# A graph network's edge sweep on TensorE: full 128x128 matmuls, grouped by kind

**Profiler page.** One profiled execution on the slowest core, in us unless ns is written; L12 is line 12 of the kernel. 1 busy time (PEld: TensorE's weight loads), 2 busy tenths in 40 slices (PEclk: granted clock), 3 DMA queues, 4 the chain that ended last, 5 costly groups with the idle time before them and its releaser, 6 DMA issues. The chain is left out here.

```text
span 4925.0 us, 98764 instructions
## 1 busy us (share of the span) xinstructions
PE 3931.5 (80%) x18986; PEld 3003.8 (61%) x18986; DVE 2839.2 (58%) x11392; ACT 1246.3 (25%) x2978; POOL 3166.4 (64%) x3345
## 2 busy tenths in 40 slices
PE   4999999999996677777777777777776777777774
PEld 3666666666664566666666566666665666666663
DVE  5555555555556655555555555555554555555555
ACT  2444444444443211111111111111112111111113
POOL 1655555555551577777775677777774777777773
PEclk8666666666666777777776677767777677667776
DMA  4322222222222222222222222222222222222222
GB/s 135 82 70 73 72 72 72 72 72 72 72 72 35 77 56 56 56 56 56 56 56 51 68 56 56 57 56 56 56 56 62 58 56 56 56 57 56 56 56 76
DMA packets 357328, 313.43 MB, mean 64 GB/s; under 512 B 212384, under 2 KB 289198, under 8 KB 357294
## 3 DMA queue, kind: packets, MB, share of 16 engines
q0 software_dynamic: 106496, 218.32, 17.3%
q1 hardware_dynamic: 249122, 91.55, 7.6%
q10 hardware_dynamic: 1676, 3.20, 0.2%
HBM read 287.74 MB, written 24.83 MB: 63 GB/s over the span
## 5 line engine op out<-in xcount | busy, mean ns | idle before, releaser
L593 POOL DMA_INDIRECT rows<-h_tab,idx_stage x2496 | 2366.9, 948 | 985.5 <-issue 681.4
L1074 PE MATMUL bank<-arena,rows 128*128 128x128 f32 x4992 | 1201.4, 362 | 764.9 <-DMA rows<-h_tab,idx_stage 739.2
L1074 PEld LDWEIGHTS bank<-arena,rows 128*128 128x128 f32 x4992 | 891.9, 243 | 1003.4 <-DMA rows<-h_tab,idx_stage 924.3
L593 POOL DMA_INDIRECT rows<-q_tab,idx_stage x832 | 786.7, 946 | 700.5 <-ACT idx_stage L603 499.3
L1096 PE MATMUL bank<-arena,w_cur 128*128 128x128 f32 x4992 | 1133.1, 419 | 0.0
L1096 PEld LDWEIGHTS bank<-arena,w_cur 128*128 128x128 f32 x4992 | 1053.0, 321 | 9.2
L1162 DVE TENSOR_TENSOR acc<-acc,bank 128x16 f32 x2496 | 423.5, 170 | 852.0 <-PE bank L1096 601.1
L603 ACT CAST idx_stage<-src_c 128x4 int32 (+1 forms) x848 | 162.7, 193 | 2938.2 <-PE bank L1074 2691.9
L1143 DVE TENSOR_SCALAR arena<-iota_row,arena 128x128 f32<-128x128 f32 x2496 | 702.8, 359 | 22.8
L705 PE MATMUL bank<-arena,w2m 128*128 128x512 f32 x416 | 410.3, 1089 | 0.0
L677 PE MATMUL bank<-arena 128*128 128x16 f32 x1664 | 384.3, 308 | 0.0
(11 more groups left out here) (184 smaller groups left out, 3112.7 us busy)
## 6 DMA issues: line engine op xcount, KB each, us to landing
rows<-h_tab,idx_stage POOLq DMA_INDIRECT x2496
arena<-fac_tab SPq DMA_DIRECT2D x2496, 0.8 KB
arena<-reset_tab SPq DMA_DIRECT2D x104, 256.0 KB
arena<-p_tab SPq DMA_DIRECT2D x832, 12.0 KB
rows<-q_tab,idx_stage POOLq DMA_INDIRECT x832
arena<-rel_tab SPq DMA_DIRECT2D x208, 48.0 KB
arena<-rel_tab SPq DMA_DIRECT2D x624, 16.0 KB
h_tab<-arena SPq DMA_DIRECT2D x36, 256.0 KB, 2.3
```

The source lines that it names most:

```text
L593: pool.indirect_dma_start(rows[:, t, :], None, table, bass.IndirectOffsetOnAxis(ap=idx_stage[:, t:t + 1], axis=0)).then_inc(row_landed[t], 16)
L1074: last = nc.tensor.matmul(banks[c][:, t * P:(t + 1) * P], rows[:, slot * GROUP + t, :], onehot[:, c, t, :], start=(t == 0), stop=True, ski ...
```

**Old kernel.**

| | before |
|---|---|
| time, median of 3 runs | 4927.74 us (4926.69 to 4928.65) |
| span of the profiled execution | 4925.0 us |
| TensorE busy | 3931.5 us (80%) |
| VectorE busy | 2839.2 us (58%) |
| ScalarE busy | 1246.3 us (25%) |
| GpSimd busy | 3166.4 us (64%) |

**Computes.**

```python
x_i = x[dst]; x_j = x[src]
feat = concatenate([x_i, x_j - x_i], axis=-1)
h = mish(feat @ W1 + b1)
m = h @ W2 + b2
agg = segment_max(m, dst, num_segments=N)      # 0 where a node has no edge
# batch norm over the nodes, then x = layernorm(x + y)
# relational layers: agg = segment_sum((x @ W[type])[src] / count[type, dst], dst) + x @ root + bias
```

**Patch.**

`p_ring` (the P rows) and `hot` (the one-hot matrix) get all 128 partitions, of which 48 hold data and 80 are zero. The type matmul takes 128 columns of weights from a padded `select_pad`, and writes 128 output rows, of which the first 8 are read. The two fill matmuls become one, BIG times (selection - 1/128) summed over 128 rows, with the shifted selection written by one more ScalarE pass. The matmuls of a kind stand together: four picks and then four type matmuls, four row transposes and then four P matmuls.

```diff
@@ -569,15 +571,16 @@
         take = carve()
         rel_ring = take([SLOTS, GROUP * P], BF16, WINDOW * SPLIT)
         reset_ring = take([SLOTS, GROUP * P], BF16)
-        p_ring = take([SLOTS * GROUP, P], BF16, WINDOW * SPLIT)
-        hot = take([2, GROUP * P], BF16, WINDOW * SPLIT)
         zc = take([2, GROUP * P])
         er = take([2, GROUP * P])
         g_t = take([2, GROUP * P])
         scanned = take([2, GROUP * P])
         scanned_t = take([2, GROUP, P])
-        select = take([2, GROUP, 3, WINDOW], BF16)
+        PICK = 3 * WINDOW
+        select_pad = take([2, GROUP * PICK + P - WINDOW], BF16)
+        select = select_pad[:, :, 0:GROUP * PICK].rearrange("p b (t c n) -> p b t c n", t=GROUP, c=3)
         select_f = take([2, GROUP, WINDOW])
+        select_miss = take([2, GROUP, WINDOW], BF16)
         rel_flat = rel_tab.rearrange("t e -> (t e)")
         reset_flat = reset_tab.rearrange("t e -> (t e)")
 
@@ -630,7 +633,7 @@
                             sp.dma_start(rel_ring[:, k, :], rel_flat[None, bass.ds(s * (GROUP * P), GROUP * P)]
                                          .to_broadcast([WINDOW * SPLIT, GROUP * P])).then_inc(side_landed[k], 16)
                             for t, b in enumerate(tile_bases(SP, s)):
-                                sp.dma_start(p_ring[:, k * GROUP + t, :], p_tab[bass.ds(b * SPLIT, WINDOW * SPLIT), :]
+                                sp.dma_start(p_ring[0:WINDOW * SPLIT, k * GROUP + t, :], p_tab[bass.ds(b * SPLIT, WINDOW * SPLIT), :]
                                              ).then_inc(side_landed[k], 16)
                         if k % 2 == 0 and active(s, 2, GROUPS):
 
@@ -669,16 +672,16 @@
                             if later(j, 2):
                                 pe.wait_ge(merged, (j - 1) * (2 * GROUP))
                             best = banks[6 + b][:, 0:GROUP * WINDOW]
-                            nc.tensor.matmul(best.rearrange("p (t n) -> p t n", n=WINDOW), big_mat[:, :], select[:, b, :, 0, :],
-                                             start=True, stop=False, skip_group_check=True)
-                            nc.tensor.matmul(best, negbig_row[:, :], ones_bf[:, 0:GROUP * WINDOW], start=False,
-                                             stop=False, skip_group_check=True)
+                            nc.tensor.matmul(best.rearrange("p (t n) -> p t n", n=WINDOW), big_mat[:, :],
+                                             select_miss[:, b, :, :], start=True, stop=False, skip_group_check=True)
                             for t in range(GROUP):
                                 nc.tensor.matmul(best[:, t * WINDOW:(t + 1) * WINDOW], scanned_t[:, b, t, :],
                                                  select_f[:, b, t, :], start=False, stop=True, skip_group_check=True)
+                            for t in range(GROUP):
+                                types = t * PICK + 2 * WINDOW
                                 last = nc.tensor.matmul(
-                                    banks[6 + b][0:R, (GROUP + t) * WINDOW:(GROUP + t + 1) * WINDOW],
-                                    select[:, b, t, 2, 0:R], select[:, b, t, 1, :], start=False, stop=True,
+                                    banks[6 + b][:, (GROUP + t) * WINDOW:(GROUP + t + 1) * WINDOW],
+                                    select_pad[:, b, types:types + P], select[:, b, t, 1, :], start=False, stop=True,
                                     skip_group_check=True)
                             last.then_inc(window_done, 1)
                         if active(s, 1, GROUPS):
@@ -740,11 +744,15 @@
                         if active(s, 5, GROUPS):
                             j = s - 5
                             act.wait_ge(select_ready, j + 1)
-                            nc.scalar.copy(select_f[:, c, :, :], select[:, c, :, 0, :]).then_inc(spread_ready, 1)
+                            nc.scalar.copy(select_f[:, c, :, :], select[:, c, :, 0, :])
+                            nc.scalar.activation(select_miss[:, c, :, :], select[:, c, :, 0, :], ACT.Identity,
+                                                 bias=miss_bias[:, :]).then_inc(spread_ready, 1)
                     run_steps(act, step, GROUPS, 5, SLOTS)
 
                 @block.vector
                 def _(dve):
+                    nc.vector.memset(select_pad[:, :, GROUP * PICK:], 0.0)
+
                     def step(s, k):
                         b, c = k % 2, (k + 1) % 2
                         if active(s, 2, GROUPS):
@@ -777,7 +785,7 @@
                             side_here(dve, s, k)
                             if later(s, 2):
                                 dve.wait_ge(z_done, s - 1)
-                            nc.vector.tensor_scalar(hot[:, b, :], rel_ring[:, k, :], iota_split[0:WINDOW * SPLIT, :], None,
+                            nc.vector.tensor_scalar(hot[0:WINDOW * SPLIT, b, :], rel_ring[:, k, :], iota_split[0:WINDOW * SPLIT, :], None,
                                                     ALU.is_equal).then_inc(hot_ready, 1)
                         if active(s, 5, GROUPS):
                             j = s - 5
```

More of the change, by code:

```diff
@@ L132, in build_gnn @@
         big_mat = sb("big_mat", [P, P], BF16)
-        negbig_row = sb("negbig_row", [1, P], BF16)
-        ones_bf = sb("ones_bf", [1, P], BF16)
+        p_ring = sb("p_ring", [P, SLOTS * GROUP, P], BF16)
+        hot = sb("hot", [P, 2, GROUP * P], BF16)
+        miss_bias = sb("miss_bias", [P, 1])
         ones_row = sb("ones_row", [1, P])
@@ L286, in _ @@
                 pool.memset(ones_row[:, :], 1.0)
-                pool.memset(ones_bf[:, :], 1.0)
-                pool.memset(negbig_row[:, :], -BIG)
                 pool.memset(big_mat[:, :], BIG)
+                pool.memset(miss_bias[:, :], -1.0 / P)
+                pool.memset(hot[:, :, :], 0.0)
+                pool.memset(p_ring[:, :, :], 0.0)
                 pool.memset(shift[:, :], 0.0)
```

**After the run.** The kernel now needs 7.2% less time.

The kernel takes 4574.14 us (median of 4 runs, 4573.01 to 4579.57) against 4928.19 us before (4 runs): ratio 0.9284, 95% interval 0.9271 to 0.9297, or 354 us less. All of it is in the changed sweep: its last merge begins at 1542.05 us of the span before and at 1186.96 us after, 355 us earlier, and the two spans (4925.0 and 4571.5 us) differ by 353.5 us.

A forecast was written before the change was run, and what follows sets the result against it. The prediction took TensorE to bound the first layer's edge sweep, with GpSimd's gathers as floor. Savings of 0.16 + 0.42 + 0.4 = 1.0 us a group, times 208, gave 205 us, plus 25 us for the clock: 4700 us, range 4565 to 4865.

The forecast's parts named there:

- TensorE bounds the sweep: First layer's edge sweep, 208 groups: TensorE busy in every microsecond, 6.82 us a group; its savings count until another engine limits.
- GpSimd's gathers are the floor: Edge sweep: four gathers of 0.95 us with 0.30 us of issue behind each make 5.0 us a group.
- The predicted ceiling of the gain: Edge sweep: with GpSimd's gathers as floor, at most 1.8 x 208 = 375 us can come off.
- The pair of transpose and P: Block of row transposes and P matmuls: 0.42 us a pair becomes 0.21 + 0.10 us, 0.42 us less a group.
- The window block: Block of pick and type matmuls, 1.76 us, hardly more than its weight loads explain: an estimated 0.4 us less a group.
- Type weights of 128 columns instead of 8: Type matmuls in the edge sweep: wider weight loads cost something, counted inside the estimates for the blocks.
- the slower case: Edge sweep: alternating shapes cost nothing, wider type loads add 0.27 us a group against 0.16 saved; 4950 us, chance 0.07.
- One fill matmul less: Fill in each group of the edge sweep: dropping one matmul saves 0.16 us, its start to the next one.
- The clock adds 25 us: TensorE in the edge sweep: denser work may keep the granted clock, 0.69 before, high longer; 25 us more saved.
- The ScalarE pass: Edge sweep: one more small ScalarE pass of about 0.25 us a group, off the path.
- the sum of TensorE's terms: Edge sweep: 0.16 + 0.42 + 0.4 = 1.0 us a group, times 208 is 205 us.

**Why the prediction was right in direction and range, and too small.**

The main cause of the 354 us: in the sweep TensorE no longer pays for a change of shape between neighbouring matmuls, so it gives up the critical path, and the group falls from 6.82 us to the 5.06 us at which GpSimd issues its four gathers. A pair of an f32 transpose and a bf16 P matmul takes 0.42 us at full clock when P has 48 rows and 0.17 us when it has 128. A pair of f32 pick and bf16 type matmul takes 0.43 us when the type weights have 8 columns and 0.25 us when they have 128. Either half of the change is enough: full shapes in the old alternating order took 4572.09 us, small shapes in the new grouped order 4567.2 us, and the change as made 4574.14 us. With both small shapes and the alternating order, and only the single fill kept, the kernel took 4927.73 us, no faster than before (4926.26 us in the same series).

The Trainium skill, in "TensorEngine Tiling (Array Packing)", Key Properties, says that changing the tiling mode drains the TensorE. The pairs above agree with it, at about 0.1 us a change (half of 0.25 us, half of 0.18 us). The traces show besides that the weight load behind a change of shape starts only with its own matmul (2 ns ahead of a type matmul of 8 columns, 4 ns ahead of a P matmul of 48 rows, medians), and well ahead of it in the same order at one shape (110 and 114 ns at full clock). So the loads are no longer hidden behind the matmul in front; that these shapes count as different tiling modes is not shown.

Point by point:

- **TensorE bounds the sweep, and GpSimd's gathers are the floor at 5.0 us a group.** Right. After the change the gathers take 1.24 us each with their issue, and with half of them left out the kernel fell by another 143 us. The predicted ceiling of the gain, 375 us, is close to the 354 us that came. The 0.30 us of issue behind a gather is right for one that does not wait for indices: after the change it is 190.5 us in 625 gaps.
- **The pair of transpose and P falls from 0.42 to 0.31 us.** Right mechanism, size too small: it fell to 0.17 us. The 0.21 us that I took for a transpose was read from a run of four at half clock, while this block ran at nearly full clock (0.92 from 1000 to 1004 us), where a transpose takes 0.12 us and a P matmul 0.05.
- **The window block is hardly more than its weight loads, and gains an estimated 0.4 us.** The gain was too small, and the reasoning did not bound it: in the timelines the block fell by 0.77 us, from 1.76 to 0.99 us, and in the mean by 0.88 us, with the same pick loads and with wider type loads. What it left out is that a load can run under the matmul in front, as it does once no shape changes between them.
- **Type weights of 128 columns instead of 8 cost something, and in the slower case 0.27 us a group.** Wrong: with the types alone set back to 8 columns TensorE was busy for 4.85 us a group, with 128 columns for 4.32 us. The wide load is the cheaper one in alternating order; where the types are grouped they start 0.025 us apart at either width.
- **One fill matmul less saves 0.16 us a group.** As a row, too little: the stretch from the fill to the first pick shrank from 0.34 to 0.04 us. The fill matmul that went had one row of weights, so it stood between two changes of shape itself. As a term of the sum it was worth nothing by itself: with only the fill changed the granted clock fell from 0.69 to 0.64, the window block and the block of transposes and P grew, and the group stayed at 6.81 us.
- **The clock adds 25 us.** Mis-sized for TensorE's own work. The block of the W2 matmul, in which no instruction changed, went from 1.77 to 1.35 us a group, 0.42 x 208 = 87 us, while the clock rose from 0.69 to 0.81. About 0.05 us of the 0.42 is not the clock's: at one clock W2 is that much shorter once it no longer follows a 48-row matmul (1.01 us before and 0.96 us after between the starts of its two passes, both at half clock).
- **The ScalarE pass stays off the path.** Right for the pace: it takes 0.34 us where I put 0.25, and TensorE waited for it 23 us in all in 900 us.

So the step that failed was the sum of TensorE's terms: 205 us from the blocks and 25 us from the clock, 230 us in all, against 354 us measured. TensorE's own saving, 6.82 - 4.31 = 2.51 us of busy time a group, was over twice the 1.0 us that I summed, and would be 522 us over 208 groups, which lies outside the range. What kept the time inside it is the floor, which was forecast and not luck: 0.75 us of the 2.51 ended as idle time of TensorE, 0.61 of it as waits for gathered rows.

What stays open is why the clock moves as it does. The runs show it at 0.64 with one fill matmul less, 0.69 before and 0.78 to 0.81 in the five kernels that keep the change or one half of it, so part of the 2.51 us is the clock's and part is the gaps'. No run separates them, but the traces bound the parts. Added up from the start-to-start times of neighbours without waits (400 to 1000 us), the group's matmuls take about 5.1 us before and 3.0 us after with all of them at full clock, and 8.1 and 5.8 us with all at half clock. By this estimate, at one and the same clock 2.0 to 2.3 us of the 2.51 come from the matmuls and their order, and 0.2 to 0.5 us from the clock. The two small shapes don't add up either: put back alone in alternating order, the 48-row P matmuls cost 0.68 us of busy time a group and the 8-column types 0.53 us, put back together 2.50 us.

**What to carry to other kernels.**

Where small matmuls alternate with full ones, compare the start-to-start of a pair with that of neighbours in one shape; if it is well above, either pad to one shape or group by shape; here one of them was enough. In a trace, look for weight loads that start with their own matmul instead of ahead of it. Before summing what a saturated engine saves, work out the next engine's time per round (busy plus its issue gaps): it caps the gain, and here it set it. A small saving on TensorE that is tried alone can vanish into the granted clock, as the single fill did here, so look at the clock before calling the saving wrong.

**What the runs showed of the hardware that was not expected.**

- A change between a 128x128 matmul and one of 48 rows, or of 8 columns, cost 0.25 us (rows) and 0.18 us (columns) for the way there and back at full clock. At half clock the pair with 48 rows took 0.62 us and the pair with 128 rows 0.32 us, and the pairs with 8 and 128 columns 0.65 and 0.45 us: the cost was 0.30 us (rows) and 0.19 us (columns), so it grew far less than the clock fell.
- The weight load of a matmul behind another shape started only with its matmul (2 to 4 ns ahead, medians); at one shape, in the same order, it started 110 ns (types) and 114 ns (P) ahead at full clock.
- Alternating f32 and bf16 at full shapes cost nothing that shows: 0.17 us a pair of transpose and P, with 0.05 us for the P matmul of 128 columns.
- The granted clock did not follow the busy share in the records. TensorE was busy in every microsecond before, at 0.69; after, it was busy for 85% at 0.81; and for 83%, with half of the gathers left out, at 0.92. The Trainium skill, in "TensorE: Matmul & The Clock Gate", What's actually happening, says that activity releases the throttle; here the busy time of the records, which counts the gaps at changes of shape as busy, was no measure of it.
